# A recommender kernel: indices loaded with the batch on partitions in three pieces, gathers written out

## Chip, cores and metric

The kernel runs on one core of a Trainium2 chip. The metric is the device time of one execution in microseconds; less is better.

## What is computed

The reference is the dot interaction of a recommender model, on a batch of 2048 with 13 dense features and 26 embedding tables of 6250 rows of 128 numbers, all in float32:

```python
h = relu(dense @ W0 + b0)                 # 13 -> 512
h = relu(h @ W1 + b1)                     # 512 -> 256
b_mlp_out = h @ W2 + b2                   # 256 -> 128
emb = vmap(lambda tbl, idx: tbl[idx])(emb_tables, emb_indices)   # 26 tables, 2048 indices each
T = concatenate([b_mlp_out[:, None, :], transpose(emb, (1, 0, 2))], axis=1)   # 2048 x 27 x 128
Z = einsum('bnd,bmd->bnm', T, T)
Z_flat = Z[:, row, col]                   # the 351 pairs above the diagonal
return concatenate([b_mlp_out, Z_flat], axis=1) @ Wp + bp        # 479 -> 512
```

An index may lie outside its table: jax wraps negative ones and clamps the rest. The index array is 26 x 2048, int32, one row per table.

## The kernel before

**Tiles.** The batch is cut into 16 tiles of 128 samples. Sample 16 p + t is on partition p in tile t. Two slots (`s` = 0 and 1) hold two tiles at a time, and a loop of 8 steps on each engine works both slots.

**Gathers.** For each tile GpSimd (POOL in the profile) issues 26 indirect DMAs, one per table (line 192). Each reads a column of 128 row numbers from `idx[s]`, one per partition, and brings 128 table rows of 512 bytes into `rows[s]`. The row number is the clamped index, plus 6250 if it is negative, plus 6250 times the table's number.

**From the index array to row numbers.** One load on SyncE's queue (line 163) brings the array as it lies: 26 partitions with 2048 numbers each. It must be turned, so that the samples lie on partitions. VectorE casts the 128 numbers of tile 0 to float (line 357), TensorE turns them (line 202), and VectorE's `row_numbers` (lines 360 to 371) makes row numbers of them in three steps, reading PSUM and writing `idx[0]`. For the other 15 tiles ScalarE casts (line 297), TensorE turns 15 times (line 206) and VectorE runs the same three steps on 390 columns into `row_idx`. In the loop VectorE copies each tile's 26 columns from `row_idx` to `idx[s]` (line 396) once the slot's tile has been turned, and GpSimd waits for that copy (`idx_ready[s]`, line 189) ahead of the 26 gathers of the slot's next tile.

**The rest of a tile.** TensorE turns the 26 gathered blocks in 7 groups (line 255, semaphore `transposed`); VectorE and ScalarE copy the groups by turns into `vecT[s]` (lines 392 and 334). The dense part (lines 226 to 235) runs between the groups of slot 0. Then come 128 small products, one per sample (line 264), a 32 x 32 block transpose on VectorE (line 403), two copies on ScalarE, three turns (line 271), six matmul records for three products with the projection's weights (line 276), a copy (line 348) and the store of the tile on SyncE's queue.

**What sets the order.** Every order is written by hand: each engine has its own program and waits on semaphores. SyncE's queue issues the index load, then 45 loads of `wp_mlp` and `wp_pair` (lines 164 to 169). ScalarE's queue issues `dense_sb` and the small weights (lines 282 to 290). TensorE first turns the indices, then `dense_sb` (line 214), and waits for `wp_pair` before its loop. VectorE sets `denseT` to ones (line 375) between the row numbers of tile 0 and those of the others, and ScalarE's copies into `denseT` (line 302) wait for it.

Of the kernel before, what the change touches and what calls it, by code (L numbers as in the profile page):

```python
# [19 lines left out]
def recommender_kernel(nc, dense, indices, w0, b0, w1, b1, w2, b2, tables, wp, bp, out):  # L20
# [5 lines left out]
    P = 128  # L26
# [19 lines left out]
    MLP_LOADS = 5 + K1  # L46

    table_rows = tables.rearrange("t v d -> (t v) d")
# [6 lines left out]
    with ctx:  # L55
        def sb(name, shape, dt=fp32):
            return ctx.enter_context(nc.sbuf_tensor(name, shape, dt))
# [4 lines left out]
        def sem(name):  # L62
            return ctx.enter_context(nc.semaphore(name))

        def slot_sems(name):
            return [sem(f"{name}{s}") for s in range(SLOTS)]

        ident = sb("ident", [P, P])
        raw_idx = sb("raw_idx", [TABLES, P, TILES], i32)
        float_idx = sb("float_idx", [TABLES, TILES, P])  # L70
        table_i = sb("table_i", [P, TABLES], i32)
        table = sb("table", [P, TABLES])
        table_plus = sb("table_plus", [P, TILES, TABLES])

        row_idx = sb("row_idx", [P, TILES + SLOTS, TABLES], i32)
        idx = [sb(f"idx{s}", [P, TABLES], i32) for s in range(SLOTS)]
# [26 lines left out]
        idx_loaded = sem("idx_loaded")  # L103
# [9 lines left out]
        first_float = sem("first_float")  # L113
        other_float = sem("other_float")
        idx_turned = sem("idx_turned")
        idx_step = sem("idx_step")
# [3 lines left out]
        idx_ready = slot_sems("idx_ready")  # L120
        gather_begun = sem("gather_begun")
# [40 lines left out]
        def _(sp):  # L162
            sp.dma_start(raw_idx[:, :, :], indices.rearrange("n (p t) -> n p t", t=TILES)).then_inc(idx_loaded, 16)
# [16 lines left out]
        def _(pool):  # L180
# [5 lines left out]
            with pool.Fori(0, STEPS) as i:  # L186
                for s in range(SLOTS):

                    pool.wait_ge(idx_ready[s], i + 1)
                    pool.sem_inc(gather_begun, 1)  # L190
                    for n in range(TABLES):
                        pool.indirect_dma_start(  # L192
                            out=rows[s][:, n, :], out_offset=None, in_=table_rows,
                            in_offset=bass.IndirectOffsetOnAxis(ap=idx[s][:, n:n + 1], axis=0),
                        ).then_inc(gathered[s][n // GROUP], 16)

        @block.tensor
        def _(pe):
            pe.wait_ge(ident_ready, 1)

            pe.wait_ge(first_float, 1)
            pe.transpose(trans_ps[0][:, 0, 0:TABLES], float_idx[:, 0, :], ident[0:TABLES, 0:TABLES])\
                .then_inc(idx_turned, 1)
            pe.wait_ge(other_float, 1)
            for t in range(1, TILES):
                mm = pe.transpose(out_ps[:, t * TABLES:(t + 1) * TABLES], float_idx[:, t, :],
                                  ident[0:TABLES, 0:TABLES])
            mm.then_inc(idx_turned, 1)
# [72 lines left out]
        def _(act):  # L281
            act.dma_start(dense_sb[:, :, :], dense.rearrange("(p t) f -> p t f", t=TILES)).then_inc(dense_loaded, 16)
# [9 lines left out]
            for first in (mlp_copied, copied_act, out_copied):  # L292
# [3 lines left out]
            act.wait_ge(idx_loaded, 16)  # L296
            act.activation(float_idx[:, 1:TILES, :], raw_idx[:, :, 1:TILES].rearrange("n p t -> n t p"), ACT.Copy)\
                .then_inc(other_float, 1)
# [52 lines left out]
        def _(dve):  # L351
# [3 lines left out]
            dve.tensor_copy(table[:, :], table_i[:, :]).then_inc(idx_step, 1)  # L355
            dve.wait_ge(idx_loaded, 16)
            dve.tensor_copy(float_idx[:, 0, :], raw_idx[:, :, 0]).then_inc(first_float, 1)
            dve.memset(row_idx[:, TILES:TILES + SLOTS, :], 0).then_inc(idx_step, 1)

            def row_numbers(dst, src, first, last, steps):  # L360


                dve.tensor_scalar(src, src, float(VOCAB - 1), float(-VOCAB), ALU.min, ALU.max).then_inc(idx_step, 1)
                dve.wait_ge(idx_step, steps + 1)
                plus = table_plus[:, first:last, :]
                dve.scalar_tensor_tensor(out=plus, in0=src, scalar=0.0,
                                         in1=table[:, :].unsqueeze(1).to_broadcast([P, last - first, TABLES]),
                                         op0=ALU.is_lt, op1=ALU.add).then_inc(idx_step, 1)
                dve.wait_ge(idx_step, steps + 2)
                return dve.scalar_tensor_tensor(out=dst, in0=plus, scalar=float(VOCAB), in1=src,  # L370
                                                op0=ALU.mult, op1=ALU.add)

            dve.wait_ge(idx_turned, 1)
            row_numbers(idx[0][:, :].unsqueeze(1), trans_ps[0][:, 0:1, 0:TABLES], 0, 1, 2).then_inc(idx_ready[0], 1)
            dve.memset(denseT[:, :], 1.0).then_inc(ones_ready, 1)
            dve.wait_ge(idx_turned, 2)
            row_numbers(row_idx[:, 1:TILES, :], out_ps[:, TABLES:TILES * TABLES].rearrange("p (t n) -> p t n", n=TABLES),
                        1, TILES, 4).then_inc(idx_step, 1)
            dve.wait_ge(idx_step, 7)
            for s in range(1, SLOTS):  # L380
                dve.tensor_copy(idx[s][:, :], row_idx[:, s, :]).then_inc(idx_ready[s], 1)
# [51 lines left out]
```

## Time and profile before

| | us |
|---|---|
| median of 3 runs (lowest, highest) | 544.44 (544.42, 546.26) |
| profiled execution: span, first to last instruction | 542.9 |
| POOL busy | 394.0 |
| TensorE busy, matmuls | 339.6 |
| ScalarE busy | 124.2 |
| VectorE busy | 96.2 |

The profile gives no time of its own for the profiled execution, only its span; the median of the runs is 1.5 us longer than that span. Granted clock of TensorE, mean over the span: 0.694. In the profile an engine's name with a q (POOLq, SPq, ACTq) is its instruction queue, PEld is TensorE's weight load, "issue" is time in which an engine waited for nothing that the profile shows, and L192 is line 192 of the kernel.

### The profile page before, as it was taken

How to read it: one execution, taken by the hardware profiler on the slowest of the kernel's cores; microseconds unless marked ns; L12 is line 12 of the kernel's file. 1: busy time of each engine (PE TensorE's matmuls, PEld its weight loads, DVE VectorE, ACT ScalarE, POOL GpSimd, SP SyncE). 2: the span in 40 equal slices, each digit the busy share in tenths (PEclk: the TensorE clock that was granted, in tenths of full speed). 3: DMA queues.
4: the chain of work that ended last, by engine and by line, in shares of the span. 5: the costliest groups of instructions: out<-in, count | busy, mean ns of one | idle time of the engine just before them, and what ended most of it. 6: DMA issues, size and time to landing. Idle time of an engine off the chain costs nothing.

```text
span 542.9 us, 11498 instructions
## 1 busy us (share of the span) xinstructions
PE 339.6 (63%) x4960; PEld 212.2 (39%) x4960; DVE 96.2 (18%) x117; ACT 124.2 (23%) x182; POOL 394.0 (73%) x423
## 2 busy tenths in 40 slices
PE   2395648972697628966388745667258761787426
PEld 2263333641455314543245524244144531445213
DVE  3021111111211211211112111202012120211111
ACT  3231201412132301322113221322112221131211
POOL 4777777777777777777777777777777777777750
PEclk9767765686767756776577665978556895667857
DMA  6333433333343333434334343333434334343330
GB/s 154 67 54 54 74 56 71 52 56 70 51 72 53 72 54 50 72 52 71 54 65 61 51 72 52 72 53 57 66 55 69 52 72 53 52 72 52 72 47 19
DMA packets 17915, 33.57 MB, mean 62 GB/s; under 512 B 7788, under 2 KB 8684, under 8 KB 17882
## 3 DMA queue, kind: packets, MB, share of 16 engines
q0 software_dynamic: 13312, 27.29, 34.1%
q1 hardware_dynamic: 3191, 5.39, 2.9%
q10 hardware_dynamic: 1404, 0.79, 0.6%
q8 instruction: 5, 0.08, 0.1%
q14 instruction: 3, 0.02, 0.0%
HBM read 29.25 MB, written 4.19 MB: 62 GB/s over the span
## 4 chain that ended last, share of the span: by engine, by line
POOL 71%; issue 24%; PE 2%; DMA 1%; DVE 1%; ACT 0%; POOLq 0%
POOL rows L192 71%; DMA rows<-in_L_rec_emb_tables_dram,idx 1%; DMA raw_idx<-in_r_emb_indices_dram 1%; PE gram_ps L264 1%; PE out_ps L276 1%; PE trans_ps L255 0%; DVE vecT L392 0%; DVE prod L403 0%; POOLq L55 0%; ACT pairs L344 0%; POOLq L186 0%; ACT vecT L334 0%; PE pair_ps L271 0%; ACT out_sb L348 0%; DVE pairT L405 0%
## 5 line engine op out<-in xcount | busy, mean ns | idle before, releaser
L192 POOL DMA_INDIRECT rows<-in_L_rec_emb_tables_dram,idx x416 | 393.1, 945 | 131.4 <-issue 126.5
L255 PE MATMUL trans_ps<-ident,rows 128*128 128x128 f32 x416 | 94.1, 367 | 127.0 <-DMA rows<-in_L_rec_emb_tables_dram,idx 111.2
L255 PEld LDWEIGHTS trans_ps<-ident,rows 128*128 128x128 f32 x416 | 62.2, 184 | 173.9 <-issue 93.5
L392 DVE COPY vecT<-trans_ps 128x512 f32<-128x512 f32 (+1 forms) x56 | 61.3, 1095 | 317.0 <-PE trans_ps L255 317.0
L334 ACT ACTIVATE vecT<-trans_ps 128x512 f32<-128x512 f32 (+1 forms) x56 | 61.9, 1105 | 145.2 <-PE trans_ps L255 145.0
L276 PE MATMUL out_ps<-wp_pair,pairT 117*128 117x512 f32 (+1 forms) x96 | 68.7, 874 | 10.4 <-DVE pairT L405 10.4
L264 PE MATMUL gram_ps<-vecT 128*27 128x27 f32 x4096 | 61.1, 220 | 19.6 <-ACT vecT L334 6.8
L264 PEld LDWEIGHTS gram_ps<-vecT 128*27 128x27 f32 x4096 | 55.3, 132 | 29.4 <-issue 18.0
L226 PE MATMUL mlp_ps<-features,w_sb 14*128 14x256 f32 x64 | 31.6, 586 | 15.1 <-DMA wp_pair<-in_L_rec_Wp_dram 8.3
L230 PE MATMUL mlp_ps<-h,w_sb 128*128 128x256 f32 x128 | 41.1, 479 | 0.0
L276 PEld LDWEIGHTS out_ps<-wp_pair,pairT 117*128 117x128 f32 (+1 forms) x96 | 23.5, 260 | 38.6 <-issue 24.9
L230 PEld LDWEIGHTS mlp_ps<-h,w_sb 128*128 128x128 f32 x128 | 31.3, 257 | 5.2
L403 DVE STREAM_TRANSPOSE prod<-gram_ps 128x864 f32<-128x864 f32 x16 | 17.3, 1083 | 75.7 <-PE gram_ps L264 75.7
L348 ACT ACTIVATE out_sb<-out_ps 128x512 f32<-128x512 f32 x16 | 9.6, 598 | 90.7 <-PE out_ps L276 90.7
L337 ACT ACTIVATE prod<-prod 128x169 f32<-128x169 f32 x16 | 5.5, 345 | 98.5 <-DVE prod L403 98.5
L226 PEld LDWEIGHTS mlp_ps<-features,w_sb 14*128 14x128 f32 x64 | 13.0, 252 | 31.1 <-ACT features L323 16.0
L268 PE MATMUL out_ps<-wp_mlp,vecT 128*128 128x512 f32 x32 | 24.9, 870 | 0.0
L271 PE MATMUL pair_ps<-ident,pairs 128*117 128x128 f32 x48 | 10.2, 325 | 18.2 <-ACT pairs L344 18.2
L312 ACT ACTIVATE h<-mlp_ps 128x256 f32<-128x256 f32 x32 | 12.4, 386 | 36.0 <-PE mlp_ps L226 36.0
L271 PEld LDWEIGHTS pair_ps<-ident,pairs 128*117 128x117 f32 x48 | 6.8, 195 | 34.8 <-ACT pairs L344 34.8
L315 ACT ACTIVATE h<-mlp_ps,b_sb 128x256 f32<-128x256 f32 x16 | 7.6, 474 | 32.3 <-PE mlp_ps L230 32.3
L405 DVE COPY pairT<-pair_ps 117x384 f32<-117x384 f32 x16 | 8.9, 558 | 30.9 <-PE pair_ps L271 30.9
(36 smaller groups left out, 80.5 us busy)
## 6 DMA issues: line engine op xcount, KB each, us to landing
rows<-in_L_rec_emb_tables_dram,idx POOLq DMA_INDIRECT x416, 3.4
out_dram<-out_sb SPq DMA_DIRECT2D x16, 256.0 KB, 2.4
w_sb<-in_L_rec_W_dram ACTq DMA_DIRECT2D x1, 512.0 KB
wp_pair<-in_L_rec_Wp_dram SPq DMA_DIRECT2D x14, 26.0 KB
wp_mlp<-in_L_rec_Wp_dram SPq DMA_DIRECT2D x1, 256.0 KB
raw_idx<-in_r_emb_indices_dram SPq DMA_DIRECT2D x1, 208.0 KB
w_sb<-in_L_rec_W_dram ACTq DMA_DIRECT2D x1, 128.0 KB
wp_pair<-in_L_rec_Wp_dram SPq DMA_DIRECT2D x6, 18.0 KB
```

Of the source, the lines that this page charges most:

```text
L192: pool.indirect_dma_start(out=rows[s][:, n, :], out_offset=None, in_=table_rows, in_offset=bass.IndirectOffsetOnAxis(ap=idx[s][:, n:n + 1] ...
L226: mm = pe.matmul(dst, w0_sb[:, c * P:(c + 1) * P], features[:, :], start=True, stop=True)
L230: mm = pe.matmul(dst, w1_sb[:, k, (c - K0) * P:(c - K0 + 1) * P], h0[:, k, :], start=(k == 0), stop=(k == K0 - 1))
L255: mm = pe.transpose(trans_ps[g % 2][:, n % GROUP, :], rows[s][:, n, :], ident[:, :])
L264: mm = pe.matmul(gram_ps[Q * j:Q * j + N, g // 16, (g % 16) * N:(g % 16 + 1) * N], v, v, start=True, stop=True)
L268: pe.matmul(out_ps[:, :], vecT[s][:, :, 0], wp_mlp[:, :], start=True, stop=False)
L271: mm = pe.transpose(pair_ps[0:PAIRS, c, :], pairs[:, c, :], ident[:, :])
L276: mm = pe.matmul(out_ps[:, :], pairT[0:k, c, :], wp_pair[0:k, c, :], start=False, stop=(c == CHUNKS - 1))
L312: act.activation(h0[:, c, :], src, ACT.Relu).then_inc(mlp_copied, 1)
L334: act.activation(vecT[s][:, :, 1 + GROUP * k:1 + GROUP * k + m].rearrange("d b n -> d n b"), trans_ps[1][:, 0:m, :], ACT.Copy).then_inc(co ...
L392: dve.tensor_copy(vecT[s][:, :, 1 + GROUP * k:1 + GROUP * k + m].rearrange("d b n -> d n b"), trans_ps[0][:, 0:m, :]).then_inc(copied_dve, 1)
L403: dve.transpose(prod[:, 0:N, :], src).then_inc(turned, 1)
```

## The change

The index array is loaded with the batch on partitions: for partition p and table n the 16 numbers of samples 16 p to 16 p + 15 are one run of 64 bytes. It comes in three loads, of tables 0 and 1, 2 to 12, and 13 to 25; the first and third are issued on SyncE's queue ahead of the weights, the second is the first load of ScalarE's queue. VectorE makes the row numbers of all 16 tiles of a piece in three steps, from and to SBUF, and then signals `idx_ready` once for each piece. `idx[s]`, `float_idx`, ScalarE's cast, TensorE's 16 turns and VectorE's 17 copies are gone. GpSimd has no loop: its 416 gathers are written out, each naming column `row_idx[:, n, t]`. It waits for the pieces ahead of tables 0, 2 and 13 of tile 0, and from tile 2 on for `transposed` ahead of each tile.

```diff
+    PIECES = [(0, 2), (2, 13), (13, TABLES)]
+
+    idx_columns = indices.rearrange("n (p t) -> p n t", t=TILES)
...
-            sp.dma_start(raw_idx[:, :, :], indices.rearrange("n (p t) -> n p t", t=TILES)).then_inc(idx_loaded, 16)
+            for k in (0, 2):
+                first, last = PIECES[k]
+                sp.dma_start(raw_idx[:, first:last, :], idx_columns[:, first:last, :]).then_inc(idx_loaded[k], 16)
...
-            with pool.Fori(0, STEPS) as i:
-                for s in range(SLOTS):
-
-                    pool.wait_ge(idx_ready[s], i + 1)
-                    pool.sem_inc(gather_begun, 1)
-                    for n in range(TABLES):
-                        pool.indirect_dma_start(
-                            out=rows[s][:, n, :], out_offset=None, in_=table_rows,
-                            in_offset=bass.IndirectOffsetOnAxis(ap=idx[s][:, n:n + 1], axis=0),
-                        ).then_inc(gathered[s][n // GROUP], 16)
+            for t in range(TILES):
+                s = t % SLOTS
+                if t >= SLOTS:
+                    pool.wait_ge(transposed, GROUPS * (t - SLOTS + 1))
+                for n in range(TABLES):
+                    for k, (first, last) in enumerate(PIECES):
+                        if t == 0 and n == first:
+                            pool.wait_ge(idx_ready, k + 1)
+                    pool.indirect_dma_start(
+                        out=rows[s][:, n, :], out_offset=None, in_=table_rows,
+                        in_offset=bass.IndirectOffsetOnAxis(ap=row_idx[:, n, t:t + 1], axis=0),
+                    ).then_inc(gathered[s][n // GROUP], 16)
...
-            pe.wait_ge(first_float, 1)
-            pe.transpose(trans_ps[0][:, 0, 0:TABLES], float_idx[:, 0, :], ident[0:TABLES, 0:TABLES])\
-                .then_inc(idx_turned, 1)
-            pe.wait_ge(other_float, 1)
-            for t in range(1, TILES):
-                mm = pe.transpose(out_ps[:, t * TABLES:(t + 1) * TABLES], float_idx[:, t, :],
-                                  ident[0:TABLES, 0:TABLES])
-            mm.then_inc(idx_turned, 1)
...
+            first, last = PIECES[1]
+            act.dma_start(raw_idx[:, first:last, :], idx_columns[:, first:last, :]).then_inc(idx_loaded[1], 16)
...
-            act.wait_ge(idx_loaded, 16)
-            act.activation(float_idx[:, 1:TILES, :], raw_idx[:, :, 1:TILES].rearrange("n p t -> n t p"), ACT.Copy)\
-                .then_inc(other_float, 1)
...
+            for k, (first, last) in enumerate(PIECES):
+                x, plus = clamped[:, first:last, :], table_plus[:, first:last, :]
+                dve.wait_ge(idx_loaded[k], 16)
+                dve.tensor_scalar(x, raw_idx[:, first:last, :], float(VOCAB - 1), float(-VOCAB), ALU.min, ALU.max)\
+                    .then_inc(idx_clamped, 1)
+                dve.wait_ge(idx_clamped, k + 1)
+                dve.scalar_tensor_tensor(out=plus, in0=x, scalar=0.0,
+                                         in1=table[:, first:last].unsqueeze(2).to_broadcast([P, last - first, TILES]),
+                                         op0=ALU.is_lt, op1=ALU.add).then_inc(idx_wrapped, 1)
+                dve.wait_ge(idx_wrapped, k + 1)
+                dve.scalar_tensor_tensor(out=row_idx[:, first:last, :], in0=plus, scalar=float(VOCAB), in1=x,
+                                         op0=ALU.mult, op1=ALU.add).then_inc(idx_ready, 1)
...
-                    dve.wait_ge(transposed, SLOTS * GROUPS * i + GROUPS * (s + 1))
-                    dve.tensor_copy(idx[s][:, :],
-                                    row_idx[:, bass.ds(SLOTS * i + SLOTS + s, 1), :].rearrange("p a n -> p (a n)"))\
-                        .then_inc(idx_ready[s], 1)
```

GpSimd's program before, from its first compute instruction to its end; a row gives line, operation, output and input, and the semaphore that it waits for (x25 is 25 alike):

```order
L181 MEMSET ident 128x128
L182 ISA
L182 IOTA table_i 128x26
L184 AFFINE_SELECT ident<-ident 128x128 [waits ident_zeroed]
L186 UNCONDITIONAL_BRANCH
L186 ISA
L192 DMA rows<-in_L_rec_emb_tables_dram,idx 128x128 [waits idx_ready0]
L192 DMA rows<-in_L_rec_emb_tables_dram,idx 128x128 x25
L192 DMA rows<-in_L_rec_emb_tables_dram,idx 128x128 [waits idx_ready1]
L192 DMA rows<-in_L_rec_emb_tables_dram,idx 128x128 x25
L186 REGISTER_ALU
L186 COMPARE_AND_BRANCH
```

The same place in the changed kernel, up to the first gathers of tile 2:

```order
L184 AFFINE_SELECT ident<-ident 128x128 [waits ident_zeroed]
L194 DMA rows<-in_L_rec_emb_tables_dram,row_idx 128x128 [waits idx_ready]
L194 DMA rows<-in_L_rec_emb_tables_dram,row_idx 128x128
L194 DMA rows<-in_L_rec_emb_tables_dram,row_idx 128x128 [waits idx_ready]
L194 DMA rows<-in_L_rec_emb_tables_dram,row_idx 128x128 x10
L194 DMA rows<-in_L_rec_emb_tables_dram,row_idx 128x128 [waits idx_ready]
L194 DMA rows<-in_L_rec_emb_tables_dram,row_idx 128x128 x38
L194 DMA rows<-in_L_rec_emb_tables_dram,row_idx 128x128 [waits transposed]
L194 DMA rows<-in_L_rec_emb_tables_dram,row_idx 128x128 x25
```

The loop's own instructions are gone, two waits stand inside the first tile, and the pair of the last two rows repeats for the 14 tiles from tile 2 on.

VectorE's program before, from the cast of the table numbers to the copy for tile 1:

```order
L355 CAST table<-table_i 128x26 [waits table_i_ready]
L357 CAST float_idx<-raw_idx 26x128 [waits idx_loaded]
L358 MEMSET row_idx 128x52
L363 TENSOR_SCALAR trans_ps<-trans_ps 128x26 [waits idx_turned]
L366 SCALAR_TENSOR_TENSOR table_plus<-trans_ps,table 128x26 [waits idx_step]
L370 SCALAR_TENSOR_TENSOR idx<-table_plus,trans_ps 128x26 [waits idx_step]
L375 MEMSET denseT 14x2048
L363 TENSOR_SCALAR out_ps<-out_ps 128x390 [waits idx_turned]
L366 SCALAR_TENSOR_TENSOR table_plus<-out_ps,table 128x390 [waits idx_step]
L370 SCALAR_TENSOR_TENSOR row_idx<-table_plus,out_ps 128x390 [waits idx_step]
L381 COPY idx<-row_idx 128x26 [waits idx_step]
```

And now:

```order
L348 CAST table<-table_i 128x26 [waits table_i_ready]
L354 TENSOR_SCALAR clamped<-raw_idx 128x32 [waits idx_loaded0,table_ready]
L357 SCALAR_TENSOR_TENSOR table_plus<-clamped,table 128x32 [waits idx_clamped]
L361 SCALAR_TENSOR_TENSOR row_idx<-table_plus,clamped 128x32 [waits idx_wrapped]
L354 TENSOR_SCALAR clamped<-raw_idx 128x176 [waits idx_loaded1]
L357 SCALAR_TENSOR_TENSOR table_plus<-clamped,table 128x176 [waits idx_clamped]
L361 SCALAR_TENSOR_TENSOR row_idx<-table_plus,clamped 128x176 [waits idx_wrapped]
L354 TENSOR_SCALAR clamped<-raw_idx 128x208 [waits idx_loaded2]
L357 SCALAR_TENSOR_TENSOR table_plus<-clamped,table 128x208 [waits idx_clamped]
L361 SCALAR_TENSOR_TENSOR row_idx<-table_plus,clamped 128x208 [waits idx_wrapped]
L363 MEMSET denseT 14x2048
```

The cast ahead of the turn is gone, the three steps stand three times behind one another, and the memset of `denseT` has moved behind all nine.

## Rows read from the trace of the kernel before

**Rows 1.** Page, busy us (share of the span) and instructions of each engine.

```profile
PE 339.6 (63%) x4960; PEld 212.2 (39%) x4960; DVE 96.2 (18%) x117; ACT 124.2 (23%) x182; POOL 394.0 (73%) x423
```

**Rows 2.** Page, chain that ended last, shares of the span by engine.

```profile
POOL 71%; issue 24%; PE 2%; DMA 1%; DVE 1%; ACT 0%; POOLq 0%
```

**Rows 3.** Line 192, all gathers: durations, idle time before them, time to landing.

```profile
L192 POOL DMA_INDIRECT rows<-in_L_rec_emb_tables_dram,idx x416: 940/945/1097, 6.4 to 525.0; - x139
...
  issue: 126.5, 415
...
DMA to landing us min/median/max: 2.4/3.4/4.0
```

**Rows 4.** Chain in order of time, 0 to 30 us: start us, us, what.

```profile
0.74 3.30 DMA raw_idx<-in_r_emb_indices_dram
...
4.07 0.28 DVE float_idx L357
...
4.48 0.29 PE trans_ps L202
...
4.79 0.20 DVE trans_ps L363
...
5.24 0.19 DVE idx L370
...
5.47 0.89 issue
...
6.37 1.10 POOL rows L192
...
7.77 0.95 POOL rows L192
```

**Rows 5.** Chain in order of time, 500 to 543 us.

```profile
511.15 1.09 POOLq L55
512.24 0.30 issue
```

**Rows 6.** Timeline of TensorE, 42 to 52 us: start us, us, instruction, [idle before].

```profile
45.97 1.98 PE L264 MATMUL gram_ps<-vecT 128*27 128x27 f32 x128 [2.07 <-issue]
```

**Rows 7.** Timeline, 0 to 43 us, and POOL's queue at line 186 (last row).

```profile
0.74 0.45 SPq L163 DMA_DIRECT2D raw_idx<-in_r_emb_indices_dram  x1
...
13.51 0.59 ACT L302 ACTIVATE denseT<-mlp_ps 13x512 f32<-13x512 f32 x1 [3.77 <-PE mlp_ps L214]
...
25.66 0.79 PE L226 MATMUL mlp_ps<-features,w_sb 14*128 14x256 f32 x1 [8.27 <-DMA wp_pair<-in_L_rec_Wp_dram]
...
42.30 0.18 DVE L396 COPY idx<-row_idx 128x26 int32 x1
...
L186 POOLq ALU_OP  x8: 32/32/49, 56.2 to 511.0; - x8
```

**Rows 8.** DMA: two loads to landing; queue 10 in 7.0:7.8, 6:8, whole run.

```profile
dense_sb<-in_r_dense_dram ACTq DMA_DIRECT2D x1, 104.0 KB, 3.6
...
out_dram<-out_sb SPq DMA_DIRECT2D x16, 256.0 KB, 2.4
...
q10 hardware_dynamic: 251, 0.02, 22.8%
...
q10 hardware_dynamic: 771, 0.21, 45.9%
...
q10 hardware_dynamic: 1404, 0.79, 0.6%
```

**Rows 9.** VectorE: first step on 390 columns; copies of line 396 (min/median/max ns).

```profile
L363 DVE TENSOR_SCALAR out_ps<-out_ps 128x390 f32<-128x390 f32 x1 | 0.6, 572 | 4.1 <-issue 4.1
...
L396 DVE COPY idx<-row_idx x16: 179/188/423, 42.3 to 529.2; 128x26 int32 x16
```

**Rows 10.** Windows, line 276: PE busy, PEld busy, granted clock, DMA share, GB/s.

```profile
461.00:478.00 17.00, 4.54 (x6) 1.50 (x6) 0.63 0.32 51
...
526.00:543.00 17.00, 2.85 (x6) 1.06 (x6) 0.70 0.07 19
```

More of the change, by code:

```diff
@@ L68, in recommender_kernel @@
         ident = sb("ident", [P, P])
-        raw_idx = sb("raw_idx", [TABLES, P, TILES], i32)
-        float_idx = sb("float_idx", [TABLES, TILES, P])
+        raw_idx = sb("raw_idx", [P, TABLES, TILES], i32)
+        clamped = sb("clamped", [P, TABLES, TILES])
         table_i = sb("table_i", [P, TABLES], i32)
         table = sb("table", [P, TABLES])
-        table_plus = sb("table_plus", [P, TILES, TABLES])
-        row_idx = sb("row_idx", [P, TILES + SLOTS, TABLES], i32)
-        idx = [sb(f"idx{s}", [P, TABLES], i32) for s in range(SLOTS)]
+        table_plus = sb("table_plus", [P, TABLES, TILES])
+        row_idx = sb("row_idx", [P, TABLES, TILES], i32)
         dense_sb = sb("dense_sb", [P, TILES, FEATURES])
@@ L100, in recommender_kernel @@
         mlp_ps = ps("mlp_ps", [P, 2, 512])
-        idx_loaded = sem("idx_loaded")
+        idx_loaded = [sem(f"idx_loaded{k}") for k in range(len(PIECES))]
         dense_loaded = sem("dense_loaded")
@@ L112, in recommender_kernel @@
         gram_zeroed = sem("gram_zeroed")
[L113 to L116, printed above, removed]
+        table_ready = sem("table_ready")
+        idx_clamped = sem("idx_clamped")
+        idx_wrapped = sem("idx_wrapped")
+        idx_ready = sem("idx_ready")
         denseT_done = sem("denseT_done")
         denseT_copied = sem("denseT_copied")
-        idx_ready = slot_sems("idx_ready")
-        gather_begun = sem("gather_begun")
         gathered = [[sem(f"gathered{s}_{k}") for k in range(GROUPS)] for s in range(SLOTS)]
@@ L354, in _ @@
             dve.wait_ge(table_i_ready, 1)
[L355 to L371, printed above, removed]
@@ L373, in _ @@
-            dve.wait_ge(idx_turned, 1)
-            row_numbers(idx[0][:, :].unsqueeze(1), trans_ps[0][:, 0:1, 0:TABLES], 0, 1, 2).then_inc(idx_ready[0], 1)
-            dve.memset(denseT[:, :], 1.0).then_inc(ones_ready, 1)
[L376 to L381, printed above, removed]
+            dve.tensor_copy(table[:, :], table_i[:, :]).then_inc(table_ready, 1)
@@ new lines, in _ @@
+            dve.wait_ge(table_ready, 1)
+            for k, (first, last) in enumerate(PIECES):
[10 more added lines that the diff above has]
+                                         op0=ALU.mult, op1=ALU.add).then_inc(idx_ready, 1)
```

## Prediction, made before the changed kernel ran

> **What bounds the kernel now.** I read the page's busy shares first. GpSimd (POOL) is busy for 394.0 of 542.9 us, more than any other engine, and TensorE for 339.6 [rows 1]. A share doesn't say who sets the end, so the chain of waits comes next: 71% of it is POOL in the gathers of line 192 and 24% is "issue", time in which the engine waited for nothing that the profile shows [rows 2]. The third view is that line alone: 416 gathers, each of 0.94 to 0.96 us but for the first of 1.10, and an idle time "issue" of 126.5 us before 415 of them, 0.30 us each [rows 3, 4]. So the pace is one gather per 1.25 us: the first starts at 6.37 us and the last at 525.0, which is 415 × 1.25 us. The span is therefore **head 6.4 us + gathers 520 us + tail 17 us**.
>
> In the head the chain in order of time [rows 4] shows: the load of the indices lands at 4.04 us, 3.30 us after its issue; a cast (0.28), a turn on TensorE (0.29) and three VectorE steps (0.20, 0.20, 0.19) follow, then 0.9 us between the ready index and the first gather. The chain at the end [rows 5] shows that POOL's instruction queue is through its last loop step at 511.15 us, while twelve gathers are still to be worked off until 526: the queue runs some 12 gathers ahead of the work, and after the loop is over the gap between gathers is still 0.30 us.
>
> The page prints no time of its own for the profiled execution. Its span of 542.9 us is 1.5 below the median of the runs, 544.44. I make the sum against the span and add the same 1.5.
>
> **The change part by part.**
>
> *Gathers written out, index column named directly.* The queue loses a loop step per 52 gathers and a signal per 26, and gains 364 more gather instructions to fetch. I cost it at nothing. What hides it is the 12 gathers of lead, 15 us. The gap of 0.30 us isn't the loop's, as it is the same between the gathers worked off after the queue had left the loop [rows 5]. Each gather still reads one 4-byte number per partition; in the 26 columns of today the offset makes no difference (the median is 945 ns, the shortest 940). Bounds: a fetch that stalls costs nothing behind the lead; if one fell ahead of the third gather, where there is no lead yet, it costs at most what TensorE's unexplained stops in its first pass cost, 2.07 us [rows 6].
>
> *Waits of the gathers.* From the third tile on, POOL waits for `transposed` directly, where it waited for a VectorE copy that itself waited for `transposed`. Before, that copy was done at 42.5 us and the queue reached the loop's end at 56.2 [rows 7]: 14 us of slack. Nothing is gained or lost. The 16 copies of 0.18 to 0.42 us [rows 9] go from VectorE, which is busy for 18% of the span: worth 0.
>
> *First piece of indices.* Two tables on 128 partitions: 16 KB in 256 runs of 64 B instead of 208 KB in runs of 8 KB. The shortest landings in the trace are 2.4 us after the issue (a gather, an output store); dense_sb, 104 KB issued at the same moment, took 3.6 [rows 8]. So it lands between 0.74 + 2.4 = 3.1 and 0.74 + 3.6 = 4.3 us. I take 2.6, near the short end since it is the smallest of these, so 3.34. Then no cast and no turn; three steps of 32 columns at 0.19 (26 columns take 0.18 to 0.20) with gaps of 0.03: 0.65; then 0.91 as today. First gather at **4.9 us instead of 6.37: −1.46**, of which 0.75 is the missing cast and turn and 0.7 the shorter landing.
>
> *Second piece, eleven tables.* This is the added wait: POOL's queue stops before gather 3, with all later gathers behind it. Gather 3 would start at 4.9 + 1.40 + 1.25 = 7.56 us, so the numbers must be ready 0.94 us earlier, at 6.62. The load is 1,408 runs of 64 B, 88 on each of 16 engines; 16 of the first piece and up to 88 of the third lie among them, 192 in all. What does a small packet cost? Between 7.0 and 7.8 us queue 10 moved 251 packets of 80 B on average in 22.8% of 16 × 0.8 us, so 11.6 ns each; from 6 to 8 us 771 packets of 270 B in 45.9% of 32 us, 19 ns; over the run 1,404 packets in 0.6% of 16 × 542.9 us, 37 ns [rows 8]. The nearest to 64 B is the first; I take 12 ns. Landing: 0.75 + 2.4 + 192 × 12 ns = 5.45 us. Three VectorE steps of 176 columns: 390 columns take 0.57 us and 26 take 0.19, so 1.04 ns a column, 0.35 each with gaps 1.1 [rows 4, 9]. Ready at 6.55, a mere 0.1 us ahead of the need. At 19 ns the gathers wait for 1.3 us and most of the gain is gone; at 37 ns landing is 10.25 and gather 3 starts at 12.3 instead of 9.02 today, +3.3 us. Because the margin is so thin I allow 0.2 us of waiting.
>
> *Third piece.* It needs to be ready at 20.4 us, 0.94 us ahead of gather 14; by the same sums it is at 7.8. Free.
>
> *What moves behind it.* SyncE's queue issues one more load (0.45 us) ahead of the weights, so TensorE's first product, which waits for wp_pair until 25.66 us [rows 7], moves to some 26.1. That eats 0.45 of the 14 us of slack above. ACT's cast of the other indices and TensorE's 15 further turns go, beside the gathers already; VectorE's memset of denseT moves to some 8 us, and ACT's denseT copies, which use it, began at 13.5.
>
> VectorE's new steps read and write only SBUF while gathers run. Of the copies that do so today, between 0.18 and 0.42 us long, none lengthened a gather [rows 3, 9]: it is the copy that is late. The Trainium skill, SBUF — State Buffer, section Who interferes with whom, speaks against this part: an operation of VectorE that takes the shared port pair blocks GpSimd's descriptor writes for its whole length, whoever issued first going first. By that rule the sum would be the one of the second rival below; no gather of this trace shows it, unless the first one's extra 0.15 us is it.
>
> *Tail.* 17 us after the last gather, with no instruction changed but a copy that hides behind the gram products. Its length hangs on TensorE's clock. In the last seven tiles the six matmuls of line 276 take 2.85 us five times and 4.54 twice, and over the 17 us behind a tile's last gather the granted clock is 0.63 in both of the latter and 0.70 to 1.00 in the others [rows 10]. The profiled execution ended on 2.85. The head shifts the pattern of work, so the last tile may fall on the other side: +1.7 us. That is about the spread of the three runs (544.42 to 546.26).
>
> **Sum:** 542.9 − 1.46 + 0.2 = 541.6; with 1.5 around it 543.1 us.
>
> **Rivals.**
> - *The second piece is late* (slower). Runs of 64 B cost as much as the average packet of this queue, 37 ns: +3.3 us on the span, **547.7**. It turns slower by over 0.5% (2.7 us, about what a measurement of this kernel can tell from no change) from 34 ns a packet. For: nothing in the trace moves 64 B runs, and three loads start together. Against: 11.6 ns for packets of 80 B.
> - *VectorE blocks the gathers.* The six steps of pieces two and three, 1.05 + 1.15 us, come on top of the gathers beside which they run: −1.3 + 2.2, **545.3**, no change that can be told.
> - *TensorE's tail falls on the low clock* in most runs: 543.1 + 1.7 to 2.4, some **545**. For: two of seven tiles.
> - *The gap of 0.30 us is the loop's after all* and goes: 415 × 0.30 = 125 us, **419**. Against it the unchanged gap after the loop's end.
> - *The change doesn't shorten the head.* The first landing stays at 4.04 us: only the 0.75 us are won, **543.9**.
>
> **Numbers.** Forecast, with the head 1.3 us shorter and the tail at full clock: 0.56. Low clock in the tail: 0.20. VectorE blocks: 0.06. Head not shortened, or an early fetch stall of 2 us: 0.07. These 0.89 all lie within 0.5%. Second piece late: 0.08, slower. Gap or pace of the gathers better: 0.03, faster. The range reaches from 542.3 (landing at the short end, no stall) to 546.5, which takes in the low clock, the port and a second piece that is late by some 2 us; outside lie the rest of the late case and the faster one.
>
> **What would show it.** Right: first gather near 4.9 us, 1.25 us to each next one also from the second to the third, no POOL wait on `idx_ready` after the first, gathers of 945 ns with gaps of 0.30, last gather near 523.7. The landing of the second piece is the step most likely off: a gap ahead of gather 3 would show it. Wrong altogether: a gather longer than 1 us beside VectorE's steps, a gap at gather 3 above 4 us, or a different gap between gathers anywhere after tile 1.

## The result and the profile after

The changed kernel takes 541.61 us in the median of 10 runs (541.28 to 543.84), the kernel before on the same chip 544.40 (544.04 to 546.99). The ratio is 0.9948, with a 95% interval of 0.9932 to 0.9963: 2.8 us faster. The interval lies below 1, so the kernel is faster. It reaches from 0.37% to 0.68%, so whether the gain is past the bound of 0.5% that the prediction used stays open. The forecast was 1.3 us, and 541.61 lies 0.7 us below the range.

The times of either kernel lie in two clusters, and the traces below tie them to TensorE's clock in the tail: before, eight of ten at 544.04 to 544.44; after, seven of ten at 541.28 to 541.83 and three at 543.21 to 543.84. The profiled execution of the changed kernel took 543.29 us and is one of the three, so its span of 541.5 us understates the gain.

The page, busy time of each engine and the gathers' row:

```profile
PE 340.8 (63%) x4944; PEld 213.5 (39%) x4944; DVE 93.4 (17%) x101; ACT 120.2 (22%) x181; POOL 393.6 (73%) x423
...
L194 POOL DMA_INDIRECT rows<-in_L_rec_emb_tables_dram,row_idx x416 | 392.8, 944 | 128.7 <-issue 126.2
```

This answers to [rows 1, 3]: the same 416 gathers of 944 ns with the same gaps, 0.30 us each, 126.2 us in all. The idle time over those 126.2 us, 2.5 us where it was 5.0, is what the view puts down to VectorE: 2.19 ahead of the first gather, and the usual 0.30 ahead of the third.

The timeline from 0 to 9 us (start us, us, engine, line, instruction, idle time before it and what ended it):

```profile
2.68 0.18 DVE L354 TENSOR_SCALAR clamped<-raw_idx 128x32 f32<-128x32 int32 x1 [1.23 <-DMA raw_idx<-in_r_emb_indices_dram]
...
3.12 0.19 DVE L361 SCALAR_TENSOR_TENSOR row_idx<-table_plus,clamped 128x32 int32<-128x32 f32 x1
...
3.60 1.10 POOL L194 DMA_INDIRECT rows<-in_L_rec_emb_tables_dram,row_idx  x1 [2.19 <-DVE row_idx L361]
3.63 0.26 DVE L354 TENSOR_SCALAR clamped<-raw_idx 128x176 f32<-128x176 int32 x1 [0.31 <-DMA raw_idx<-in_r_emb_indices_dram]
...
4.29 0.34 DVE L361 SCALAR_TENSOR_TENSOR row_idx<-table_plus,clamped 128x176 int32<-128x176 f32 x1
...
4.95 0.27 DVE L354 TENSOR_SCALAR clamped<-raw_idx 128x208 f32<-128x208 int32 x1 [0.31 <-DMA raw_idx<-in_r_emb_indices_dram]
...
5.00 1.03 POOL L194 DMA_INDIRECT rows<-in_L_rec_emb_tables_dram,row_idx  x1 [0.30 <-issue]
...
5.66 0.38 DVE L361 SCALAR_TENSOR_TENSOR row_idx<-table_plus,clamped 128x208 int32<-128x208 f32 x1
6.34 0.94 POOL L194 DMA_INDIRECT rows<-in_L_rec_emb_tables_dram,row_idx  x1 [0.30 <-DVE row_idx L361]
```

Read against [rows 4]: the first piece is there at 2.58 us instead of 4.04, the three steps end at 3.31 instead of 5.43, and the first gather starts at **3.60 us instead of 6.37**. From the end of the last step to the gather it is now 0.29 us; it was 0.94. Gather 3 follows at 6.34 us without a wait, as the second piece was ready at 4.63. Gather 2 takes 1.03 us beside VectorE's steps of the third piece.

The landing is 0.10 us ahead of the first step at 2.68. The chain of the same kernel in its second trace (the last experiment) shows what lies between: the first step waits for two semaphores, and one of the waits is a step of its own in VectorE's queue. With the gaps around it, it takes 0.07 us more than the single wait of before.

```profile
0.75 1.84 DMA raw_idx<-in_r_emb_indices_dram
...
2.62 0.02 DVEq L353
```

How long each load took from issue to landing (KB, us):

```profile
raw_idx<-in_r_emb_indices_dram SPq DMA_DIRECT2D x1, 104.0 KB, 3.7
...
raw_idx<-in_r_emb_indices_dram ACTq DMA_DIRECT2D x1, 88.0 KB, 2.9
raw_idx<-in_r_emb_indices_dram SPq DMA_DIRECT2D x1, 16.0 KB, 1.8
```

16 KB land in 1.8 us, below all that [rows 3, 8] showed. The second piece, 88 KB, takes 2.9 where the prediction had 4.7.

The end of the chain in order of time:

```profile
507.88 1.22 POOLq L57
...
519.40 3.38 DMA rows<-in_L_rec_emb_tables_dram,row_idx
...
533.65 4.55 PE out_ps L270 x6
538.22 0.60 ACT out_sb L341
```

The queue is through at 507.88 us and the gathers run on to 522.8, at the pace of before. The tail has the projection's matmuls at 4.55 us; in the profiled execution of before they took 2.85 [rows 10], so 1.7 of the 3.1 us by which the last gather starts earlier are given back, in this execution. Over these six matmuls the mean granted clock is 0.63; in the kernel's second trace it is 1.00 and they take 2.85 us. Of the traces of this study that have a time of their own beside others of their kernel, the six that end on 2.86 us are all in the lower cluster, those on 4.55 or 5.50 in the upper one, but for one between the two. TensorE's wait for wp_pair ended at 25.99 us instead of 25.66.

### The profile page after: what moved, and what is told of

Read it like the earlier page. It is cut to its first block, busy times and chain, and to the rows that moved or that the text cites. A ratio compares the mean times of both kernels' runs of the same rounds, so it can differ in the third digit from the quotient of the medians.

```text
span 541.5 us, 11395 instructions
## 1 busy us (share of the span) xinstructions
PE 340.8 (63%) x4944; PEld 213.5 (39%) x4944; DVE 93.4 (17%) x101; ACT 120.2 (22%) x181; POOL 393.6 (73%) x423
## 4 chain that ended last, share of the span: by engine, by line
POOL 71%; issue 23%; PE 2%; DMA 1%; DVE 1%; ACT 0%; POOLq 0%; SPq 0%
POOL rows L194 71%; PE out_ps L270 1%; DMA raw_idx<-in_r_emb_indices_dram 1%; DMA rows<-in_L_rec_emb_tables_dram,row_idx 1%; PE gram_ps L258 1%; PE trans_ps L249 0%; POOLq L57 0%; DVE vecT L374 0%; DVE prod L380 0%; ACT pairs L337 0%; ACT vecT L327 0%; PE pair_ps L265 0%; ACT out_sb L341 0%; DVE pairT L382 0%; SPq L163 0%
## 5 line engine op out<-in xcount | busy, mean ns | idle before, releaser
L194 POOL DMA_INDIRECT rows<-in_L_rec_emb_tables_dram,row_idx x416 | 392.8, 944 | 128.7 <-issue 126.2
L249 PEld LDWEIGHTS trans_ps<-ident,rows 128*128 128x128 f32 x416 | 65.2, 189 | 160.1 <-issue 99.7
L270 PE MATMUL out_ps<-wp_pair,pairT 117*128 117x512 f32 (+1 forms) x96 | 71.5, 904 | 10.4 <-DVE pairT L382 10.4
L258 PE MATMUL gram_ps<-vecT 128*27 128x27 f32 x4096 | 57.7, 210 | 20.4 <-ACT vecT L327 6.8
L258 PEld LDWEIGHTS gram_ps<-vecT 128*27 128x27 f32 x4096 | 50.9, 122 | 30.5 <-issue 20.9
L220 PE MATMUL mlp_ps<-features,w_sb 14*128 14x256 f32 x64 | 36.8, 674 | 22.1 <-DMA wp_pair<-in_L_rec_Wp_dram 15.2
L224 PE MATMUL mlp_ps<-h,w_sb 128*128 128x256 f32 x128 | 46.1, 524 | 0.0
L224 PEld LDWEIGHTS mlp_ps<-h,w_sb 128*128 128x128 f32 x128 | 34.5, 285 | 6.0
L220 PEld LDWEIGHTS mlp_ps<-features,w_sb 14*128 14x128 f32 x64 | 15.1, 292 | 40.1 <-issue 22.6
L262 PE MATMUL out_ps<-wp_mlp,vecT 128*128 128x512 f32 x32 | 20.9, 735 | 0.0
```

The lines of the kernel that those rows point to most:

```text
L194: pool.indirect_dma_start(out=rows[s][:, n, :], out_offset=None, in_=table_rows, in_offset=bass.IndirectOffsetOnAxis(ap=row_idx[:, n, t:t ...
L220: mm = pe.matmul(dst, w0_sb[:, c * P:(c + 1) * P], features[:, :], start=True, stop=True)
L224: mm = pe.matmul(dst, w1_sb[:, k, (c - K0) * P:(c - K0 + 1) * P], h0[:, k, :], start=(k == 0), stop=(k == K0 - 1))
L249: mm = pe.transpose(trans_ps[g % 2][:, n % GROUP, :], rows[s][:, n, :], ident[:, :])
L258: mm = pe.matmul(gram_ps[Q * j:Q * j + N, g // 16, (g % 16) * N:(g % 16 + 1) * N], v, v, start=True, stop=True)
L262: pe.matmul(out_ps[:, :], vecT[s][:, :, 0], wp_mlp[:, :], start=True, stop=False)
```

## The experiments

My theory after the result: all of the gain is in the head, in three terms, the shorter landing (4.04 to 2.58, 1.46 us), the missing cast and turn (1.39 us from landing to ready index became 0.73: 0.66) and 0.65 us between the ready index and the first gather. Sum 2.77, which is 6.37 − 3.60. The rival is the loop: the gathers written out run at a better pace. The kernel before has medians of 544.4, 545.64, 545.21 and 544.58 us in the four comparisons, on different chips or times, so each time below is held against the one run beside it.

### The gathers written out, alone

```diff
-            with pool.Fori(0, STEPS) as i:
-                for s in range(SLOTS):
-                    pool.wait_ge(idx_ready[s], i + 1)
-                    pool.sem_inc(gather_begun, 1)
+            for t in range(TILES):
+                s = t % SLOTS
+                pool.wait_ge(idx_ready[s], t // SLOTS + 1)
+                pool.sem_inc(gather_begun, 1)
```

> The kernel before with its gathers written out and nothing else changed: the wait for the index copy and the signal of line 190 stay ahead of each tile's gathers. Theory (the gain is in the head): first gather at 6.37 us as before, time within 0.3 us of before. If the loop costs pace: the 26 gathers of a tile take 32.455 us as in the changed kernel instead of 32.49, so some 0.5 us off. Rival (the written-out gathers bring the gain): some 2.8 us faster.

545.88 us beside 545.64, ratio 1.0003 (0.9992 to 1.0014). The timeline of its head:

```profile
4.30 0.25 DVE L356 CAST float_idx<-raw_idx 26x128 f32<-26x128 int32 x1 [2.85 <-DMA raw_idx<-in_r_emb_indices_dram]
...
5.46 0.18 DVE L369 SCALAR_TENSOR_TENSOR idx<-table_plus,trans_ps 128x26 int32<-128x26 f32 x1
...
6.61 1.10 POOL L191 DMA_INDIRECT rows<-in_L_rec_emb_tables_dram,idx  x1 [5.19 <-DVE idx L369]
```

The load landed 0.23 us later than in the first trace of before, and everything behind it has moved by the same. From the end of the last step (5.64) to the gather it is 0.97 us. Writing the gathers out brings nothing that these runs can tell, 0.6 us at most, and not the 2.8 us of the rival. The rival falls. The chain of this trace between the last step and the gather shows the signal itself, 0.02 us, with the long gap behind it:

```profile
5.68 0.02 POOLq L189
5.69 0.92 issue
```

### The same without the signal

```diff
                 pool.wait_ge(idx_ready[s], t // SLOTS + 1)
-                pool.sem_inc(gather_begun, 1)
```

> As the kernel before with its gathers written out, and the signal between the wait and the first gather left out, so that the gather itself carries the wait. Theory: between the end of the index step on VectorE and the first gather 0.29 us pass, as in the changed kernel, instead of 0.94; first gather at 5.72 us, time 0.65 us below the written-out kernel with the signal. Rival (the 0.65 us come from the other index tile or from the load): 6.37 us, same time.

```profile
4.16 0.26 DVE L355 CAST float_idx<-raw_idx 26x128 f32<-26x128 int32 x1 [2.71 <-DMA raw_idx<-in_r_emb_indices_dram]
...
5.32 0.18 DVE L368 SCALAR_TENSOR_TENSOR idx<-table_plus,trans_ps 128x26 int32<-128x26 f32 x1
5.79 1.10 POOL L190 DMA_INDIRECT rows<-in_L_rec_emb_tables_dram,idx  x1 [4.38 <-DVE idx L368]
```

Its chain has only this between the two:

```profile
5.52 0.28 issue
```

The last step ends at 5.50 us and the gather starts at 5.79, 0.29 us later. So the third term has its cause, the signal between wait and gather, which nothing in the kernel before waits for. It isn't the signal's own length, 0.02 us. The likely reason is that with the signal there, the signal carries the wait, and the gather's own preparation in the queue begins after it, while without it the gather itself carries the wait and has been prepared by then; no view shows that preparation, so the reason is inferred. The first gather is at 5.79 us and not at 5.72, since the load landed 0.1 us late. The time missed the expectation of 0.65 us less: the median is 546.35 beside 545.64, ratio 1.0003 (0.999 to 1.0016), where the experiment above had 545.88. Seven of its twelve executions lie at 546.28 to 547.63 and five at 543.67 to 544.95, while in the experiment above ten of twelve lie at 545.40 to 546.11. Lower cluster against lower cluster it is 1.2 us faster, of which 0.8 are the start of the first gather. That more of its executions end on a slow tail would hide it, but only one of the twelve has a trace (it ends on 2.86 us), so this isn't shown, and what makes one kernel meet that tail more often than another stays open.

### The signal put back in the changed kernel

```diff
                             pool.wait_ge(idx_ready, k + 1)
+                            if k == 0:
+                                pool.sem_inc(gather_begun, 1)
```

> The changed kernel with one signal put back between the wait for the first piece and the first gather. Theory: first gather at 3.60 + 0.65 = 4.25 us, time 0.6 us above the changed kernel. Rival: 3.60 us, no change.

543.66 us beside 545.64, ratio 0.9971 (0.9959 to 0.9983), where the changed kernel had 0.9948 (0.9932 to 0.9963). The gain is 0.8 us smaller by the medians and 1.3 us by the ratios, in two comparisons whose intervals overlap; the expected 0.6 fits, but these times alone don't prove it. The trace does:

```profile
2.75 0.18 DVE L357 TENSOR_SCALAR clamped<-raw_idx 128x32 f32<-128x32 int32 x1 [1.30 <-DMA raw_idx<-in_r_emb_indices_dram]
...
3.20 0.19 DVE L364 SCALAR_TENSOR_TENSOR row_idx<-table_plus,clamped 128x32 int32<-128x32 f32 x1
...
4.34 1.10 POOL L197 DMA_INDIRECT rows<-in_L_rec_emb_tables_dram,row_idx  x1 [2.93 <-DVE row_idx L364]
...
5.75 1.10 POOL L197 DMA_INDIRECT rows<-in_L_rec_emb_tables_dram,row_idx  x1 [0.30 <-issue]
```

From the last step's end at 3.39 to the gather it is 0.95 us, with the same signal of 0.02 us in it. The same 0.65 us come back in the other direction. Gather 2 takes 1.10 us here, beside VectorE's steps.

### All tables in one piece

```diff
-    PIECES = [(0, 2), (2, 13), (13, TABLES)]
+    PIECES = [(0, TABLES)]
```

(and only this load, on SyncE's queue.)

> The changed kernel with all 26 tables in one load of 3328 runs of 64 bytes and one set of three VectorE steps. If many short runs cost 12 ns each on 16 engines (208 per engine, 2.5 us) on top of the 1.9 us that the first piece took: landing near 0.75 + 4.4 = 5.1 us; the three steps of 416 columns take 0.6 each, ready near 7.0, first gather at 7.3 us, 3.7 us above the changed kernel, slower than before by 0.9. If the runs cost next to nothing and only bytes count: landing near 4.0, first gather at 6.2.

545.87 us beside 545.64, ratio 1.0000 (0.9986 to 1.0014).

```profile
5.02 0.38 DVE L352 TENSOR_SCALAR clamped<-raw_idx 128x416 f32<-128x416 int32 x1 [3.57 <-DMA raw_idx<-in_r_emb_indices_dram]
...
6.06 0.59 DVE L359 SCALAR_TENSOR_TENSOR row_idx<-table_plus,clamped 128x416 int32<-128x416 f32 x1
6.93 1.10 POOL L194 DMA_INDIRECT rows<-in_L_rec_emb_tables_dram,row_idx  x1 [5.52 <-DVE row_idx L359]
```

3,328 runs land 4.2 us after the issue, and the first gather is at 6.93, 0.6 us later than before (expected were 7.3 and 0.9 us more in time). The time is that of the kernel before within the interval. The new layout alone is worth nothing here; the turn that it saves is paid by a load that lands 0.9 us later than the one in runs of 8 KB [rows 4] and by steps over 416 columns. The landings of 256 and 3,328 runs differ by 2.3 us, for 192 more packets on each of 16 engines if they are spread evenly: an estimate of 12 ns a packet, what the prediction took.

### A first piece of one table

```diff
-    PIECES = [(0, 2), (2, 13), (13, TABLES)]
+    PIECES = [(0, 1), (1, 13), (13, TABLES)]
```

> The changed kernel with pieces of 1, 12 and 13 tables. Half the runs (128) in the first piece. If a small load's landing is mostly a fixed time: 1.8 to 1.9 us after the issue, as with two tables, and the first gather at 3.5 to 3.6 us. If each run counts (12 ns on 16 engines): 0.1 us less. Gather 2 now needs the second piece; it was ready at 4.64 us with 11 tables, and gather 2 can start at 5.0, so no wait is expected. Time as the changed kernel within 0.3 us.

542.86 us beside 545.21, ratio 0.9957 (0.9939 to 0.9975).

```profile
2.51 0.17 DVE L354 TENSOR_SCALAR clamped<-raw_idx 128x16 f32<-128x16 int32 x1 [1.06 <-DMA raw_idx<-in_r_emb_indices_dram]
...
3.39 1.10 POOL L194 DMA_INDIRECT rows<-in_L_rec_emb_tables_dram,row_idx  x1 [1.97 <-DVE row_idx L361]
...
4.53 0.36 DVE L361 SCALAR_TENSOR_TENSOR row_idx<-table_plus,clamped 128x192 int32<-128x192 f32 x1
...
5.16 0.94 POOL L194 DMA_INDIRECT rows<-in_L_rec_emb_tables_dram,row_idx  x1 [0.67 <-DVE row_idx L361]
```

Half the runs land 0.17 us earlier, 1.7 us after the issue, so most of a small load's landing doesn't shrink with its size. But the expectation of no wait missed: twelve tables are ready at 4.89 us, gather 2 could have started at 4.79, and it starts at 5.16, 0.37 us late. What the first gather won is lost at the second.

### A first piece of six tables

```diff
-    PIECES = [(0, 2), (2, 13), (13, TABLES)]
+    PIECES = [(0, 6), (6, 16), (16, TABLES)]
```

> The changed kernel with pieces of 6, 10 and 10 tables: 768 runs, 48 KB in the first. The landing of the first piece should lie between the 1.9 us of 256 runs and the 4.27 us of 3328: on a straight line 2.3 us after the issue, three steps of 96 columns 0.75 us in all, first gather near 4.1 us. If the landing has a floor and then grows faster, it is above 2.6.

```profile
3.58 0.21 DVE L354 TENSOR_SCALAR clamped<-raw_idx 128x96 f32<-128x96 int32 x1 [2.13 <-DMA raw_idx<-in_r_emb_indices_dram]
...
4.66 1.20 POOL L194 DMA_INDIRECT rows<-in_L_rec_emb_tables_dram,row_idx  x1 [3.24 <-DVE row_idx L361]
```

It lands at 3.47 us, 2.7 after the issue, above the line's 2.3. The second piece is on the engines at the same time; whether that is the 0.4 us wasn't tried. First gather at 4.66, one run at 544.37 us.

### Two pieces: the late second piece made real

```diff
-    PIECES = [(0, 2), (2, 13), (13, TABLES)]
+    PIECES = [(0, 2), (2, TABLES)]
```

(with no third load.)

> The changed kernel with two pieces, tables 0 and 1, then 24 tables on ScalarE's queue. This is the rival of the late second piece made real: 3072 runs land some 4.1 us after the issue at 4.9, three steps of 384 columns take some 1.6 us, ready at 6.5; gather 3 starts at 6.8 us instead of 6.34, and everything behind it 0.45 us later than in the changed kernel. If the steps between are hidden in another way, gather 3 stays at 6.34.

544.58 us beside 545.21, ratio 0.9979 (0.9963 to 0.9994).

```profile
5.33 0.36 DVE L354 TENSOR_SCALAR clamped<-raw_idx 128x384 f32<-128x384 int32 x1 [2.02 <-DMA raw_idx<-in_r_emb_indices_dram]
...
6.31 0.56 DVE L361 SCALAR_TENSOR_TENSOR row_idx<-table_plus,clamped 128x384 int32<-128x384 f32 x1
7.14 0.94 POOL L194 DMA_INDIRECT rows<-in_L_rec_emb_tables_dram,row_idx  x1 [1.21 <-DVE row_idx L361]
```

24 tables land at 5.3 us, 0.4 later than expected. Ahead of gather 3 GpSimd is idle for 1.21 us, 0.9 more than the usual gap, and it starts at 7.14. The mechanism of the first rival exists, and the whole chain behind it moves by the wait, 0.8 us against the changed kernel. It takes twice the tables of the second piece to get there.

### More work on VectorE beside the gathers

```diff
+            for r in range(8):
+                dve.tensor_scalar(spare[:, r, :], raw, float(VOCAB - 1), float(-VOCAB), ALU.min, ALU.max)
+            for r in range(8, 16):
+                dve.scalar_tensor_tensor(out=spare[:, r, :], in0=plus, scalar=float(VOCAB), in1=x,
+                                         op0=ALU.mult, op1=ALU.add)
+            for r in range(16, 24):
+                dve.tensor_copy(spare[:, r, :], x)
             dve.memset(denseT[:, :], 1.0).then_inc(ones_ready, 1)
```

> The changed kernel with 24 more VectorE operations of 416 columns between SBUF tiles behind the index steps (8 clamps, 8 with two inputs, 8 copies, some 11 us), whose results nobody reads. If VectorE's hold of the shared port blocks the gathers: gathers 3 to 11 are longer than 0.95 us each, by up to the length of the operations beside them (0.4 to 0.6 us). If it is VectorE that waits: gathers stay at 0.94 and VectorE's operations are stretched. The second gather of the changed kernel, 1.03 us, speaks for a small effect of the first kind, near 0.1 us per gather.

```profile
6.17 2.72 DVE L368 TENSOR_SCALAR spare<-raw_idx 128x416 f32<-128x416 int32 x8
6.45 0.95 POOL L195 DMA_INDIRECT rows<-in_L_rec_emb_tables_dram,row_idx  x1 [0.31 <-DVE row_idx L362]
...
7.70 0.99 POOL L195 DMA_INDIRECT rows<-in_L_rec_emb_tables_dram,row_idx  x1 [0.31 <-issue]
8.81 4.08 DVE L370 SCALAR_TENSOR_TENSOR spare<-table_plus,clamped 128x416 f32<-128x416 f32 x8
8.99 1.21 POOL L195 DMA_INDIRECT rows<-in_L_rec_emb_tables_dram,row_idx  x1 [0.30 <-issue]
...
12.01 1.20 POOL L195 DMA_INDIRECT rows<-in_L_rec_emb_tables_dram,row_idx  x1 [0.30 <-issue]
12.82 2.73 DVE L373 COPY spare<-clamped 128x416 f32<-128x416 f32 x8
13.51 0.99 POOL L195 DMA_INDIRECT rows<-in_L_rec_emb_tables_dram,row_idx  x1 [0.30 <-issue]
...
16.11 0.94 POOL L195 DMA_INDIRECT rows<-in_L_rec_emb_tables_dram,row_idx  x1 [0.30 <-issue]
```

Beside the clamps and the copies a gather takes 0.95 to 0.99 us, beside the steps with two SBUF inputs 1.20 or 1.21, and 0.94 once VectorE is at its memset. The operations themselves aren't stretched: eight clamps in 2.72 us are 0.34 each, where the one of the one-piece kernel took 0.38. So VectorE does slow the gathers, by 0.26 us each where it reads two SBUF tiles without a pause, and nowhere for the length of its own operations. Beside the short steps of the index pieces, which read two SBUF tiles too, the effect comes and goes: gather 2 of the changed kernel takes 1.03 us in its first trace and 0.945 in its second, gather 2 takes 1.10 with the signal put back, and with a first piece of one table it takes 0.94. What decides that stays open. In the changed kernel it is 0.09 us at most. This kernel has one run, 546.49 us, which is compared with nothing.

### Pieces of one, eight and seventeen tables

```diff
-    PIECES = [(0, 2), (2, 13), (13, TABLES)]
+    PIECES = [(0, 1), (1, 9), (9, TABLES)]
```

> The changed kernel with pieces of 1, 8 and 17 tables: the earlier first gather of a one-table piece (3.39 us) without the late second one. Eight tables land some 2.8 us after the issue, three steps of 128 columns take 0.9, ready at 4.45; gather 2 can start at 4.79. Expected: gather 2 at 4.8 us, gather 3 at 6.05 instead of 6.34, 0.3 us below the changed kernel run beside it, too little for the clock of one run to tell; if the second piece is late again, gather 2 is at 5.0 or later and nothing is won.

```profile
3.32 1.10 POOL L194 DMA_INDIRECT rows<-in_L_rec_emb_tables_dram,row_idx  x1 [1.91 <-DVE row_idx L361]
...
4.15 0.29 DVE L361 SCALAR_TENSOR_TENSOR row_idx<-table_plus,clamped 128x128 int32<-128x128 f32 x1
...
4.73 0.95 POOL L194 DMA_INDIRECT rows<-in_L_rec_emb_tables_dram,row_idx  x1 [0.30 <-DVE row_idx L361]
```

The second piece is ready at 4.44 us and gather 2 starts at 4.73, so the first gather's 0.28 us stay won: gather 3 is at 5.98 us. By the clock it is 543.18 us beside 544.58, ratio 0.9949 (0.9931 to 0.9968), with four runs at 541.28 to 541.90 and six at 543.13 to 544.01 (its trace ends on 5.50 us); the changed kernel's six runs beside it lie at 541.48 to 541.92. It beats the kernel before; whether it beats the changed one these runs can't tell.

### Both kernels again

> The kernel before, unchanged, on this chip. If the pace of the gathers is the execution's and not the kernel's: 26 gathers take 32.46 or 32.52 us, as in other traces of this study, whichever kernel it is. If it is the kernel's, it is 32.49 as in its first trace. First gather at 6.37 us within 0.25.

> The changed kernel, unchanged, on this chip. First gather at 3.6 us, third at 6.34. Pace as in the line above: 32.455 us again for 26 gathers if it is the kernel's, anything of 32.45 to 32.53 if it is the execution's. Time 2.7 us below before, as in the first comparison.

544.49 us and 541.77 us beside 544.58 in all runs of before; the changed kernel's ratio is 0.9942 (0.9924 to 0.9959). The gathers' row of the kernel before, and then that of the changed kernel (shortest, median and longest ns, first and last start):

```profile
L192 POOL DMA_INDIRECT rows<-in_L_rec_emb_tables_dram,idx x416: 940/944/1097, 6.3 to 524.5; - x139
```

```profile
L194 POOL DMA_INDIRECT rows<-in_L_rec_emb_tables_dram,row_idx x416: 940/944/1097, 3.6 to 521.8; - x139
```

From the first start to the last it is 518.2 us in both. In the first two traces it was 518.7 for the kernel before and 518.3 for the changed one, in other kernels of the study 519.2 to 519.4 (written out with the signal, signal put back, one piece). Two traces of one kernel differ by up to 0.5 us, and the signal, which the kernel before has too, doesn't go with the longer ones. That all of the 0.2% to and fro is the execution's and not the kernel's is inferred from this; none of the three slower kernels was traced twice. Here, with both at one pace and with 2.85 us for the last projection in both, the spans are 542.2 and 540.0, and the last gather is earlier by 2.7 us, as is the first.

## Why the prediction was wrong, point by point

- **What bounds the kernel, and that only the head can change: right.** The gathers' pace and the lead of the queue are as they were within what executions differ, and the tail's instructions too. Writing the gathers out was costed at nothing, and alone it is worth nothing that the runs can tell.
- **First piece, the landing: the term that was mis-sized.** The step "The shortest landings in the trace are 2.4 us after the issue" took 2.4 us for a floor. It was the shortest of transfers of 64 KB (a gather) and more. 16 KB took 1.8 us, one table 1.6 to 1.7. The term was 0.7 us and is 1.46.
- **Cast and turn: right but for 0.1 us**, 0.75 forecast, 0.66 measured. The first step's second wait, 0.07 us, was not in the sum.
- **"then 0.91 as today": the step that failed.** The time between ready index and first gather was carried over as a constant. It hung on a signal between the wait and the gather, which the change removes: 0.94 became 0.29. The chain showed the 0.9 us [rows 4], and line 190 stood in the code between the wait and the gather, but I counted it only among the things that the lead hides. The first gather has no lead. Taken away in the old layout and put back in the new, the signal changes the time between ready index and first gather by 0.65 us either way.
- **Second piece: right that it is no stall, wrong by how much.** The packet price of 12 ns is what the one-piece kernel comes to. But the landing was 2.9 us and not 4.7. The base was 1.8 us and not 2.4, and few of the third piece's packets, issued half a microsecond later, lie among it: of its 1,664 packets 87 run before 3.0 us, when at most 84 of the second piece's 1,408 are left. What is over the base, 1.1 us, would be 88 packets of 12 ns each. That is an estimate and holds roughly: eight tables landed in 2.8 us and twelve in 3.1, which by the same sum would be 2.6 and 3.0. The margin was not 0.1 us but 1.4 (4.63 against the 6.05 that gather 3 needed), and the 0.2 us allowed for waiting weren't used.
- **VectorE beside the gathers.** The rival priced the whole length of its operations. By the Trainium skill, SBUF — State Buffer, section Who interferes with whom, copies and clamps in a two-port mode block GpSimd fully, and an operation with two SBUF inputs contends only with what reads SBUF. The trace differs: no gather is blocked for the length of an operation, copies and clamps cost one up to 0.05 us and the two-input ones, where they follow without a pause, 0.26. Whether these copies and clamps ran in a two-port mode no view says. The prediction's sign of being wrong altogether, a gather longer than 1 us beside VectorE's steps, did show, 1.03 us, and cost 0.09.
- **The tail on the low clock: the mechanism was right**, and, as far as the traces tell, it is why single executions differ by 1.7 us or more. It didn't decide the median. The stretch of 17 us in which the prediction read the clock is too long to tell the two ends apart: over the last 17.5 us of the changed kernel's first trace it is 0.70, which the prediction had for fast ends, and the six matmuls take 4.54 us.
- **The range.** Its lower end of 542.3 was given as a landing at the short end and no stall. From the prediction's own terms that is 543.1 − 0.24 − 0.2 = 542.7; neither figure reaches the measured one.

The landing came 0.76 us earlier than the 3.34 us of the forecast, the steps took 0.08 longer, the gap was 0.62 shorter than 0.91, and the waiting went unused: 543.1 − 0.76 + 0.08 − 0.62 − 0.2 = 541.6.

## What to carry to other kernels

Where a kernel is one long chain behind a head, every step of the head counts in full, and what a queue's lead hides everywhere else is not hidden for the first instruction: ask of each instruction between a wait and the first use what it keeps from being prepared. A landing time isn't bounded below by the shortest one in the trace if the new load is smaller than all of those: here 2.4 us became 1.8. Give such a term a wide lower bound, or measure it. Look, too, for signals that nothing waits for: the one that cost 0.65 us here was such a one, and could have been deleted by itself. Cutting a load in pieces pays by the first piece's landing, and the second one must be sized by when its first reader could start: with two, one and one tables in front it was 11 tables without a wait, 12 with 0.37 us of one, and 8 without.

## What the runs showed that I had not expected

- A signal between a wait and an indirect gather costs 0.65 us where the gather is the first of its queue, though the signal itself takes 0.02.
- Gathers are 0.26 us longer beside back-to-back VectorE operations of 416 columns that read two SBUF tiles, and at most 0.05 longer beside copies and clamps between SBUF tiles.
- A load of 16 KB in 256 runs of 64 bytes lands in 1.8 us, one of 8 KB in 1.6 to 1.7.
- The pace of 416 gathers differs by 0.2% between traces (518.2 to 519.4 us), which is as much as 1.2 us of a run. The part that two traces of one kernel show is 0.5 us.
- The first gather takes 1.10 us also where nothing runs beside it, as with two pieces, where VectorE was idle from before its start until 5.33 us.
